# Turning the rows of the inner layer: from TensorE transposes to VectorE block transposes

### What is the reference?

```python
gate = ragged_dot(xs, w_gate, group_sizes)      # [rows, 1024] x [1024, 512]
up   = ragged_dot(xs, w_up, group_sizes)        # [rows, 1024] x [1024, 512]
down = ragged_dot(silu(gate) * up, w_down, group_sizes)   # [rows, 512] x [512, 1024]
...
shared = silu(x @ sw_gate) * (x @ sw_up) @ sw_down
return routed + shared
```

### Which lines change?

TensorE's four transposes are gone. VectorE does the turn instead by sixteen block transposes, each from 32 partitions and 128 columns of `silu` into 32 partitions of bank 5, in 32x32 blocks; they stand between its splits of the second and the third matrix. By this the inner index comes out in another order, in which the partition holds the quarter and the last five bits; the rows of the third matrix are therefore loaded in the same order, in four pieces of 32 partitions.

```diff
-LOADS = (16 * QB, 16 * QB, 16)
+LOADS = (16 * QB, 16 * QB, 16 * QB)
...
                 for q in range(QB):
-                    sp.dma_start(chunk(c, I)[q * QP:(q + 1) * QP], of[q]).then_inc(s_raw[c], 16)
+                    sp.dma_start(chunk(c, I if c < 2 else H)[q * QP:(q + 1) * QP], of[q]).then_inc(s_raw[c], 16)
...
                 else:
-                    sp.dma_start(chunk(c, H), src[s * I:(s + 1) * I, :].rearrange("(k p) n -> p k n", p=P)).then_inc(s_raw[c], 16)
+                    by_quarters(c, src[s * I:(s + 1) * I, :])
...
+            def hidden_turned(t):
...
+                v.wait_ge(s_h, t + 1)
+                v.sem_inc(s_passed)
+                for q in range(QB):
+                    for r in range(QB):
+                        last = v.transpose(bank[5][q * QP:(q + 1) * QP, :].rearrange("p (k r j) -> p k r j", k=IB, r=QB)[:, :, r],
+                                           silu[r * QP:(r + 1) * QP, q * P:(q + 1) * P].rearrange("p (k i) -> p k i", k=IB))
+                last.then_inc(s_hT, 1)
...
                     with v.If(last > 0):
                         split_lo(1, range(PARTS), set_no * PARTS + PARTS)
+                hidden_turned(t)
+                if not early:
                     with v.If(ended > 0):
                         split_lo(2, range(PARTS), set_was * PARTS + PARTS)
...
-                pe.wait_ge(s_h, t + 1)
-                after(pe, s_hlo, t)
-                for m in range(IB):
-                    last = pe.transpose(bank[5][:, m * P:(m + 1) * P], silu[:, m * P:(m + 1) * P], ident[:])
-                last.then_inc(s_hT, 1)
```

More of the change, by code:

```diff
@@ L268, in shared_set @@
                 else:
-                    sp.dma_start(chunk(c, H), src[s * I:(s + 1) * I, :].rearrange("(k p) n -> p k n", p=P)).then_inc(s_raw[c], 16)
+                    by_quarters(c, src[s * I:(s + 1) * I, :])
             def picked_set(e, c, src):
                 sp.wait_ge(s_wlo[c], e * PARTS + PARTS * SH)
[L273 to L277, removed]
+                by_quarters(c, src.rearrange("e k n -> (e k) n")[bass.ds(e * src.shape[1], src.shape[1]), :])
             def load_rows(i):
```

### What did one profiled run look like?

The page is one execution under the profiler, slowest core; times in us unless marked ns, Lnnn a source line. Parts: engine busy times, 40 slices in busy tenths (PEclk is TensorE's granted clock), DMA queues, the critical chain, the costliest instruction groups (busy, mean ns, idle before and its releaser), DMA issues.

```text
span 6309.1 us, 95699 instructions
## 1 busy us (share of the span) xinstructions
PE 6157.5 (98%) x28267; PEld 5098.1 (81%) x28269; DVE 2343.7 (37%) x3562; ACT 1989.1 (32%) x3511; POOL 2980.2 (47%) x2744
## 2 busy tenths in 40 slices
PE   5998999999999999999999999999999999999998
PEld 4887778888878888888888888888888888888887
DVE  7884545322223322343323333333233333343231
ACT  6774211221222222232322222223233333243221
POOL 6672002555144544544545445454454444554544
PEclk9999999999999999999999999999999999999999
DMA  3544322432255544565555555555576666576333
GB/s 120 167 157 138 97 59 61 104 63 63 60 105 100 104 82 82 106 141 103 105 100 106 102 102 106 100 105 104 99 146 124 121 121 122 106 163 121 65 61 60
DMA packets 309154, 654.98 MB, mean 104 GB/s; under 512 B 86814, under 2 KB 119584, under 8 KB 309088
## 3 DMA queue, kind: packets, MB, share of 16 engines
q0 software_dynamic: 155296, 322.67, 30.2%
q1 hardware_dynamic: 153792, 331.53, 20.1%
HBM read 441.39 MB, written 210.34 MB: 103 GB/s over the span
## 4 chain that ended last, share of the span: by engine, by line
PE 94%; DMA 2%; DVE 1%; issue 1%; POOL 1%; ACT 1%; SPq 0%; DVEq 0%; POOLq 0%; ACTq 0%
PE bank L1188 30%; PE bank L1190 30%; PE bank L1189 30%; PE bank L1327 2%; PE bank L1183 1%; DMA idx_g<-slots 1%; PE bank L1237 1%; DMA scr<-tokens 0%; POOL scr L437 0%; DMA tokens<-scr 0%; DMA scr<-tokens,idx_q 0%; POOL w_raw L387 0%; POOL w_raw L391 0%; ACT w_raw L601 0%; DMA out_dram<-scr 0%
## 5 line engine op out<-in xcount | busy, mean ns | idle before, releaser
L1190 PE MATMUL bank<-w_hi,xT_lo 128*128 128x512 f32 x5856 | 2289.5, 391 | 0.0
L1188 PE MATMUL bank<-w_hi,xT_hi 128*128 128x512 f32 x5600 | 2221.6, 397 | 15.3 <-issue 10.4
L1189 PE MATMUL bank<-w_lo,xT_hi 128*128 128x512 f32 x5600 | 2183.7, 390 | 0.0
L437 POOL DMA_INDIRECT scr<-tokens,idx_q x1088 | 1079.3, 992 | 482.3 <-issue 242.6
L1190 PEld LDWEIGHTS bank<-w_hi,xT_lo 128*128 128x128 f32 x5856 | 1102.7, 188 | 237.3
L1188 PEld LDWEIGHTS bank<-w_hi,xT_hi 128*128 128x128 f32 x5600 | 1054.9, 188 | 226.5 <-issue 19.5
L1189 PEld LDWEIGHTS bank<-w_lo,xT_hi 128*128 128x128 f32 x5600 | 1056.1, 189 | 209.7
L461 POOL DMA_INDIRECT out_dram<-row_out,idx_s x270 | 466.5, 1728 | 1533.7 <-ACT row_out L697 1524.4
L1188 PE MATMUL bank<-w_hi,hT 128*128 128x512 f32 x2928 | 1145.3, 391 | 10.1 <-issue 6.0
L1189 PE MATMUL bank<-w_lo,hT 128*128 128x512 f32 x2928 | 1141.8, 390 | 0.0
L1190 PE MATMUL bank<-w_hi,hT 128*128 128x512 f32 x2672 | 1041.6, 390 | 0.0
(11 more groups left out here) (195 smaller groups left out, 3920.3 us busy)
## 6 DMA issues: line engine op xcount, KB each, us to landing
w_raw<-in_L_ffn_w_gate_dram SPq DMA_DIRECT2D x128, 512.0 KB, 8.7
w_raw<-in_L_ffn_w_up_dram SPq DMA_DIRECT2D x128, 512.0 KB, 16.9
w_raw<-in_L_ffn_w_down_dram SPq DMA_DIRECT2D x32, 2048.0 KB, 7.9
scr<-tokens SPq DMA_DIRECT2D x64, 512.0 KB
out_dram<-row_out POOLq DMA_DIRECT2D x64, 512.0 KB, 14.1
scr<-tokens,idx_q POOLq DMA_INDIRECT x1088, 2.8
scr<-in_x_dram SPq DMA_DIRECT2D x32, 512.0 KB, 5.9
out_dram<-row_out SPq DMA_DIRECT2D x32, 512.0 KB, 8.1
```

The lines of the kernel that those rows point to most:

```text
L437: pool.indirect_dma_start(out=row_in[:, r * QH:(r + 1) * QH], out_offset=None, in_=token_quarters, in_offset=bass.IndirectOffsetOnAxis(ap= ...
L1188: pe.matmul(dst, xs[0], ws[0], start=first, stop=False)
L1189: pe.matmul(dst, xs[0], ws[1], start=False, stop=False)
L1190: return pe.matmul(dst, xs[1], ws[0], start=False, stop=last)
```

### How long did it take before?

| what | before |
|---|---|
| time, median of 3 runs | 6307.79 us (6306.77 to 6310.64) |
| the profiled execution: its own time, its span | 6310.63 us, 6309.1 us |
| TensorE (PE) busy | 6157.5 us, 98% of the span |
| VectorE (DVE) busy | 2343.7 us, 37% |
| ScalarE (ACT) busy | 1989.1 us, 32% |
| share of TensorE in the chain that ended last | 94% |
| transposes on TensorE (L1327) | 1336, four in each of 334 tiles |
| split of a quarter of a matrix on VectorE (L780) | 408 times, 1218 ns each on average |

### What happened to the run time?

The kernel now needs 1.7% less time.

| what | before | after |
|---|---|---|
| time, median | 6307.28 us (6306.69 to 6310.64, 4 runs) | 6204.11 us (6199.48 to 6205.24, 4 runs) |
| ratio, 95% interval | | 0.9831, [0.982, 0.9842] |
| span of the profiled execution | 6309.1 us | 6203.7 us |
| granted clock, mean | 0.994 | 0.990 |

The kernel is faster by 103 us, 1.7%. The time lies above the forecast of 6161 us and just outside of its range, whose upper end was 6198 us.

What follows compares the result with a forecast made beforehand. The prediction took TensorE, busy 98% of the span, to bound the kernel. Taking off its transposes (334 tiles x 0.44 = 147 us), with no net cost added elsewhere, gave 6307.8 - 147, about 6161 us, range 6138 to 6198.

Steps and rivals of the forecast that it cites:

- Removing the transposes gains 0.44 us per tile, 147 us, all on the path: TensorE at the tile's end: without four transposes 0.69 us instead of 1.13 us, so 0.44 us in each of 334 tiles.
- a granted clock of 1.00 in the tile loop: TensorE in the tile loop: granted clock 1.00 in the windows looked at, part of the case that TensorE bounds the kernel.
- Sixteen small transposes take 2.5 to 5 us, and nearly all fits into VectorE's idle time: VectorE, each tile: 0.15 to 0.3 us per transpose, set against 4.62 us idle waiting for ScalarE.
- For the routing tiles a few microseconds in the range: Routing tiles, where VectorE is fuller: a few microseconds left in the range for the added transposes.
- The third matrix in four pieces, loaded a whole set ahead: no wait from it: Third matrix's load: four pieces instead of one, a whole set ahead, expected to cause no wait.
- In a tile that changes the set the transposes end in time: Set-change tiles: second matrix's split (four times 1.2 us) comes first; transposes end near next silu, ahead of its down products.
- The way to the other side: 0.69 us per small transpose, ending near 6525 us: VectorE: 11 us per tile; 34 set changes stall about 8 us, 20 routing tiles about 5 us; slower had chance 0.05.

### Why the prediction missed

The kernel is faster mainly because TensorE no longer does four transposes per tile: the step from tile to tile fell from 16.81 to 16.32 us, 164 us over 334 tiles, and with the two costs below nearly away (one transpose of sixteen left on VectorE, third matrix in one piece) the kernel took 6156.4 us, 152 us less than the 6308.5 us of before beside it. The change as it is took 6204.1 against 6307.3 us: VectorE's own time gave back 27 us and the load of the third matrix in pieces, with the new order of its rows, 25 us. The forecast of 6161 us (6138 to 6198 us) had the gain and left both of these costs nearly out. The executions of one kernel spread over 4 to 15 us, so each effect is known to a few us.

- **Removing the transposes gains 0.44 us per tile, 147 us, all on the path.** The mechanism held: TensorE is back to back across the tile's end. With all transposes on TensorE again and the load still in pieces the kernel took 6328.9 us, 125 us more than the change. The term was too small by 17 us: it came from two rows at the seam, while the whole tile's step fell by 0.49 us, as some of the products right behind those rows also came up to 0.24 us apart, in place of 0.23 us. This error hid part of the miss: with 164 us the same sum would have been about 6144 us. The prediction also read a granted clock of 1.00 in the tile loop; in the windows from 1060 us on that held, but in the kernel before it was 0.97 from 860 to 1060 us, among the routing tiles.
- **Sixteen small transposes take 2.5 to 5 us, and nearly all fits into VectorE's idle time.** They took 5.37 us, 0.324 us each and 0.336 us from one to the next, a little over the upper end. In ordinary tiles the time does fit: VectorE still waits 6.45 us for TensorE ahead of its next multiplication.
- **For the routing tiles a few microseconds in the range.** This is a step that failed. With the routing's work between the tiles VectorE had 1.02 us free in a step of 16.75 us; with the transposes the step took 21.82 us and no part of its chain was TensorE's. Turning the first 22 tiles on TensorE again gave 6184.5 us, 20 us less than the change's 6204.1 us in spite of 11 us more on TensorE. With one transpose in place of sixteen in all tiles the kernel took 6177.1 us, so fifteen of them cost 27 us in all; in the traces 18 us of that lie in the ten steps from 16 to 26. I had read the idle time of an ordinary tile and the sum over the kernel, and not the tiles where VectorE had nearly none.
- **The third matrix in four pieces, loaded a whole set ahead: no wait from it.** This is the other step that failed. The pieces alone, with all turning on TensorE, made the kernel before 23 us slower (6328.9 against 6306.0 us), and the change with one piece took 6179.0 us, 25 us less than in pieces. I asked when the matrix is needed, and not what else is loaded beside it. The rows that follow it on SyncE's queue came late, and so did the gathered rows, which GpSimd issues: VectorE waited 46.6 and 100.1 us for the two with four pieces, 15.2 and 18.8 us with one. Of these 113 us only 25 us reached the kernel's time. Whether the number of pieces or the new order of the rows makes the load slower, no run separates.
- **In a tile that changes the set the transposes end in time.** In the tile looked at they did: they ended at 3030.1 us, 4.1 us ahead of the next multiplication. Still, the 267 steps among the picked experts lost 12 us against before (from 3.8 us below the usual step to 8.4 us above it in sum). With the matrix in one piece 7 us of that went away (1.1 us above), with one transpose of sixteen and the four pieces 9.5 us (1.1 us below), so in these steps most of the loss needs both causes together.
- **The way to the other side: 0.69 us per small transpose, ending near 6525 us.** By its own terms (34 stalls of 8 us and 20 of 5 us) it is 6533 us. It did not happen, since one took 0.324 us; but its mechanism, a stall in the routing tiles, did, at 5 us in the worst of them.

Of the 61 us given back (164 us less the 103 us measured), pieces and VectorE's time account for 48 us (6204.1 - 6156.4 us). What holds the last 13 us is open; with both costs nearly away about 7.5 us of them lie in the single step at the first change of the set, which is 8.2 us above the usual step there and 0.6 us above it in the kernel before; VectorE waited 9.1 us for rows in it.

How a load in pieces is slower is shown only as a sum: for the same bytes the packets took 131 us more of the sixteen engines, about 4 us for each load of 2 MB. The Trainium skill, in "DMA: Bandwidth & Descriptors", Rules for kernel authors, says that transfers to separate halves of the partitions share the same engines, so one transfer to 128 partitions is the better choice. This case agrees for quarters: the packets took 22.2% of the span in pieces, with the new order of the rows, and 20.1% in one.

### What carries over to other kernels?

Work that moves from a full engine to one that is idle on average must be priced in the stretch where the second engine is fullest: look at the step there, not at the share of the span. When a layout change also changes a load, ask which other loads run beside it or behind it, and not only when its own data is needed. A gain per tile is best read from the step between equal events of neighbouring tiles, which holds what two rows at the seam leave out.

### What did the runs show of the hardware?

A block transpose of 32 partitions and 128 columns took 0.324 us, one of 128 partitions and 1024 columns 1.24 us: an eighth of the columns took a quarter of the time. If both have the same fixed part, though the first writes to a PSUM bank and the second does not, an estimate from the two is about 0.19 us each and 1.0 ns for a column. The Trainium skill, in "VectorE: DVE Perf Modes", the section on the TRN2 errata, speaks of a fixed extra latency for each instruction whose source is SBUF; the two durations are in line with a fixed part, but no run here measures it.

These transposes wrote straight into a PSUM bank (L940, bank<-silu). The same page, The three transpose paths, lists SBUF as the place where VectorE's transposes go; the trace shows PSUM as well, 5344 times.

Where VectorE paced the tiles, TensorE's clock also fell: after the change the granted clock was 0.93 on average from 929 to 1060 us, between its levels of 2.4 and 1.2 GHz, in a stretch in which TensorE waited for VectorE again and again and was busy for 117.72 of 131 us. Before, it was 1.00 in a stretch of the same work (920 to 1026 us, busy for 105.16 of 106 us). Whether the clock cost time of its own there, no run isolates; in the chain of waits from 966 to 990 us, within that stretch, no TensorE stands.
